# The order of GpSimd's step in the dense part of a graph-network kernel: gathers of edge rows ahead of x + c

## The chip, the cores and the metric

One core of a Trainium2 chip runs the whole kernel in one launch. The metric is the device time in microseconds (us). Times of the engines are read from one profiled execution. PE is TensorE's matmul, PEld its weight load, DVE is VectorE, ACT ScalarE, POOL GpSimd, SP SyncE.

## What is computed

Two layers of a graph network on 100,000 nodes of 128 numbers and 25,000 edges, in fp32:

```python
h = relu(layernorm(x))
k, q = h @ Wk, h @ Wq;  v = edge_attr_128 @ Wv              # 8 heads
att = segment_softmax(<k[src], q[dst]> + w * W_dis, dst)
he = segment_sum(v * att, dst)                              # 0 for nodes without edges
beta = sigmoid([he, h, he - h] @ W_beta)
he = beta * h + (1 - beta) * he
u = layernorm(he) * ln1_g + ln1_b
x = x + layernorm(relu(u @ W_ff1) @ W_ff2 + he)

h = relu(layernorm(x))
Wij = (ssp(edge_attr_32 @ w_f1 + b_f1) @ w_f2 + b_f2) * w
agg = segment_sum((h @ w_in + b_in)[dst] * Wij, src)
x = x + ssp(agg @ w_o1 + b_o1) @ w_o2 + b_o2                # ssp(0 @ w_o1 + b_o1) @ w_o2 + b_o2 is a constant row c
```

## The kernel before

There are two blocks of code with a barrier between them. The first holds the dense part, which the change touches. It computes, for all nodes, the result as if a node had no edges (he = 0 and agg = 0, so the second layer adds only the row c), and beside it, for the edges, the attention and its running sums, which it spills to DRAM. The second block corrects the rows of the nodes that have edges.

In the dense part the nodes run in 98 groups of 1024 (a tile of 128 partitions x 1024 numbers: four pairs of nodes, each pair interleaved). The edges run in 49 groups of 512, one for every two node groups. Each engine walks a list of pieces (`walk`): in step n a piece with lag l works on node group n - l (EACH) or, in every second step, on edge group (n - l)/2 (SPARSE). The order in the list is the order on the engine, and engines meet at semaphores only. After the first steps, eight steps make one round of a hardware loop.

What the steps of the prediction touch, by line:

- SP loads the nodes' x into one of four buffers (L493, after L684 and L558 of four groups before), loads the edges' indices and attributes (L473 to L477), spills, and stores the result (L500).
- POOL, in step n, before the change: `d_base`, x + c of group n - 2 (L558, 128 x 1024, out of place into `d_xc`, one of four buffers); then four of the eight gathers of an edge group's x rows (`f_gathers`, L543, issued by the helper at L451): tiles 0 to 3 in odd steps, 4 to 7 in even ones; then `d_products`, the product of the clipped x with the gate's row (L551), which waits for DVE's L684 of the same group.
- DVE, in step n, in order: the result y * rstd + (x + c) of group n - 5 (L754, eight instructions that read `d_y` and `d_xc`); in odd steps the edges' sums (L661, L664, L668) and flags (L610, L611, L617, L619), in even ones their divisors (L654); the gate's dots of group n - 1 (L694, L697, L701); in odd steps the running maxima (L633 to L641), in even ones the product k * q (L625); the residual, first half (L733); the gates (L707 to L716); the statistics of x (L676); the residual, second half (L733); the shift (L722, L724); a scan in odd steps (L647) or the normalising of gathered rows in even ones (L601); the clipped x of group n (L684) with its statistics (L687); the statistics of y (L744); and in odd steps the statistics of the eight gathered tiles (L187) with their small combining steps (L197 to L204).
- PE transposes (L928), multiplies up (L940) and down (L953) in two halves of a group, and has the edges' products between them: L892, L900 to L903, L908 and L909 (behind DVE's L625), L915 to L917. Its second L953 stands behind DVE's first L733, and DVE's second L733 behind that.
- In the second block POOL has products with a triangular mask (L1102) and DVE a scan (L1164), which the prediction looks at once.

Of the kernel before, what the change touches and what calls it, by code (L numbers as in the profile page):

```python
# [63 lines left out]
def walk(eng, ticks, pieces, parts=(1,), a_round=U, depth=5):  # L64

    last = max(lag for _, lag, _ in pieces)
    reach = max(lag + depth * kind.every for kind, lag, _ in pieces)
    first = -(-reach // a_round)  # L70
    rounds = (ticks - 1) // a_round

    def peeled(n):
        for kind, lag, step in pieces:
            if 0 <= n - lag < ticks and (n - lag) % kind.every == 0:
                step(At(0, (n - lag) // kind.every, 0, kind.slots, lambda c: c, lambda c, parts: 16 * parts * c))

    if rounds <= first:
        for n in range(ticks + last):
            peeled(n)  # L80
        return
    for n in range(first * a_round):
        peeled(n)
    with eng.Fori(first, rounds) as q:  # L84
        counts = {}
        for kind in dict.fromkeys(kind for kind, _, _ in pieces):
            per = a_round // kind.every
            turns = per // kind.slots
            low = -(reach // kind.every) - 1
            ones = {c: eng.snap(q * per + c) for c in range(low, per + 1)}  # L90
            sixteens = {(c, n): eng.snap(q * (16 * n * turns) + 16 * n * c)
                        for c in range(low // kind.slots, turns + 1) for n in parts}
            counts[kind] = (per, ones, sixteens)
        for m in range(a_round):
            for kind, lag, step in pieces:
                if (m - lag) % kind.every == 0:
                    per, ones, sixteens = counts[kind]
                    step(At(q, (m - lag) // kind.every, per, kind.slots, ones.__getitem__,
                            lambda c, n, table=sixteens: table[c, n]))
    for n in range(rounds * a_round, ticks + last):  # L100
        peeled(n)


EACH = Groups(1, U)
SPARSE = Groups(2, U)
ROUND = 8
# [8 lines left out]
def held(eng, passed, sem, value):  # L115


    if not isinstance(value, int):
        eng.wait_ge(sem, value)  # L119
        eng.sem_inc(passed, 1)  # L120
    elif value > 0:
        eng.wait_ge(sem, value)


def build(nc, x, x_pairs, attrT, fT, w_col, w_row, src_col, dst_col, next_col, src_row, dst_row,
# [7 lines left out]
    GROUPS = -(-N // RD)  # L133
# [15 lines left out]
    with ctx:  # L149
# [240 lines left out]
        def by_pair(tile):  # L390
            return tile.rearrange("p (q d t) -> p q d t", q=PAIRS, t=2)

        def by_node(tile):
            return tile.rearrange("p (q d t) -> p q t d", q=PAIRS, t=2)
# [55 lines left out]
        def gather(pool, to, dram, index, last_row, signal):  # L450
            pool.indirect_dma_start(to, None, dram, bass.IndirectOffsetOnAxis(ap=index, axis=0),  # L451
                                    bounds_check=last_row, oob_is_err=False).then_inc(signal, 16)
# [9 lines left out]
        with nc.Block() as block:  # L462
# [44 lines left out]
            @block.gpsimd  # L507
            def _(pool):
                pool.memset(ident[:], 0.0)
                pool.memset(upper[:], 1.0)  # L510
                pool.memset(head_of[:], float(D // HEADS) ** -0.5)
                pool.memset(head_to[:], 1.0)
                pool.memset(zeros[:], 0.0).then_inc(zeroed, 1)
                pool.iota(trash_i[:], pattern=[[P, T]], base=TRASH, channel_multiplier=1).then_inc(made, 1)
                pool.wait_ge(zeroed, 1)
                pool.affine_select(out=ident[:], in_=ident[:], compare_op=ALU.not_equal, fill=1.0, base=0,
                                   pattern=[[-1, P]], channel_multiplier=1).then_inc(made, 1)
                pool.affine_select(out=upper[:], in_=upper[:], compare_op=ALU.is_gt, fill=0.0, base=0,
                                   pattern=[[1, P]], channel_multiplier=-1).then_inc(made, 1)

                wide = D // HEADS
                pool.affine_select(out=head_of[:], in_=head_of[:], compare_op=ALU.is_ge, fill=0.0, base=0,
                                   pattern=[[-wide, HEADS]], channel_multiplier=1)
                pool.affine_select(out=head_to[:], in_=head_to[:], compare_op=ALU.is_ge, fill=0.0, base=0,
                                   pattern=[[1, P]], channel_multiplier=-wide).then_inc(made, 1)
                pool.wait_ge(made, 4)
                pool.affine_select(out=head_of[:], in_=head_of[:], compare_op=ALU.is_ge, fill=0.0, base=wide - 1,
                                   pattern=[[wide, HEADS]], channel_multiplier=-1)
                pool.affine_select(out=head_to[:], in_=head_to[:], compare_op=ALU.is_ge, fill=0.0, base=wide - 1,
                                   pattern=[[-1, P]], channel_multiplier=wide)  # L530
                pool.tensor_copy(trash[:], trash_i[:]).then_inc(made_too, 1)

                pool.wait_ge(c_dve, 5)

                def f_gathers(tiles_of_rows):
                    def step(a):
                        s, k = a.slot(2), a.slot(U)
                        if tiles_of_rows[0] == 0:
                            held(pool, pool_passed, f_loaded[k], a.landed(0, 5))
                            held(pool, pool_passed, f_xn_done, a.done(2))  # L540
                            held(pool, pool_passed, f_xd_out[a.slot(U, 2)], a.landed(2))
                        for i in tiles_of_rows:
                            gather(pool, f_x[:, s, i], x, f_idx[:, k, i // T, i % T:i % T + 1], N - 1, f_got[k])  # L543
                    return step

                def d_products(a):

                    s = a.slot(2)
                    held(pool, pool_passed, d_v_done, a.done())
                    held(pool, pool_passed, d_dot_done, a.done(2))  # L550
                    pool.tensor_tensor(by_pair(d_prod[:, s]), by_pair(d_v[:, s]), wb_b_pairs, ALU.mult).then_inc(d_prod_done, 1)  # L551

                def d_base(a):

                    k = a.slot(U)
                    held(pool, pool_passed, d_loaded[k], a.landed())
                    held(pool, pool_passed, d_out_done, a.done(U))
                    pool.tensor_tensor(d_xc[:, k].rearrange("p (q t d) -> p q t d", q=PAIRS, t=2), by_node(d_x[:, k]), c_b_pairs, ALU.add)\  # L558
                        .then_inc(d_xc_done, 1)

                walk(pool, GROUPS, [(EACH, 2, d_base), (SPARSE, 1, f_gathers((0, 1, 2, 3))), (SPARSE, 2, f_gathers((4, 5, 6, 7))),
                                    (EACH, 0, d_products)], (1, 5), ROUND)

            @block.vector
            def _(dve):
# [1031 lines left out]
```

## Time and profile before

| | us |
|---|---|
| median of 3 runs (lowest to highest) | 4136.14 (4132.23 to 4136.61) |
| the profiled execution | 4138.58 |
| its span, first to last instruction | 4136.9 |
| busy in the span: PE, PEld, DVE, ACT, POOL | 2864.7, 1952.1, 3007.1, 1854.6, 2140.1 |

From the page's costliest groups (line, engine, operation, shapes, count; busy us, mean ns of one; idle time just before them and what ended it):

```profile
L551 POOL TENSOR_TENSOR room<-room,wb_row 128x1024 f32<-128x1024 f32 x98 | 195.0, 1990 | 1176.1 <-DVE room L684 1176.1
...
L451 POOL DMA_INDIRECT room<-in_x_dram,room x392 | 410.3, 1047 | 104.2 <-issue 96.4
...
L733 DVE SCALAR_TENSOR_TENSOR room<-room,bank 128x128 f32<-128x128 f32 x784 | 219.2, 341 | 142.3 <-PE bank L953 142.3
...
L754 DVE SCALAR_TENSOR_TENSOR room<-room 128x128 f32<-128x128 f32 x784 | 299.3, 452 | 24.8 <-issue 24.7
...
L558 POOL TENSOR_TENSOR room<-room,c_row 128x1024 f32<-128x1024 f32 x98 | 233.8, 2386 | 0.0
```

How to read it: the dense part takes the first 2120 us or so of the span. `room` is one large SBUF tensor of which all working buffers are parts; `bank` is PSUM. So an instruction whose inputs are `room<-room` has all its tensor operands in SBUF, and one with `room<-room,bank` has one of them in PSUM. A line's instructions that follow one another closely are merged into one row of a timeline, with their count behind the x.

### The profile page before, as it was taken

To read this page: it belongs to the slowest core of one execution; us is meant where nothing else is said; L and a number is where in the kernel's file an instruction comes from. 1 tells how busy PE (TensorE), PEld (TensorE's weight loads), DVE (VectorE), ACT (ScalarE), POOL (GpSimd) and SP (SyncE) were. 2 spreads that over 40 slices of the span, in tenths; PEclk is the share of its full clock that TensorE was granted. 3 is DMA by queue.
4 is the path that set the end of the run, shared out by engine and by line. 5 is a ranking of instruction groups with operands and counts; after the bars stand their busy time and mean duration, and the time that the engine had idled before them with its cause. 6 is when DMAs were issued, how large, how long until landed. Compare 5 with 4: busy or idle time off the path is not lost. (4 is left out here: it accounts for less than half of the span.)

```text
span 4136.9 us, 50773 instructions
## 1 busy us (share of the span) xinstructions
PE 2864.7 (69%) x11374; PEld 1952.1 (47%) x11374; DVE 3007.1 (73%) x9721; ACT 1854.6 (45%) x4708; POOL 2140.1 (52%) x1733
## 2 busy tenths in 40 slices
PE   5677776676777667777774888888888886444443
PEld 3444444444444444444442767667667665222221
DVE  6999998988989899998985888777777772111111
ACT  4454444544444454454443555555555552222222
POOL 5444343334334344344320566666666666888887
PEclk9888888888878888887885666665665665555555
DMA  6522222222222222222212233333223321333333
GB/s 238 186 89 77 80 80 79 75 79 73 81 79 79 75 80 73 81 79 73 81 50 65 59 60 59 59 67 60 59 58 58 58 48 17 31 31 31 32 31 29
DMA packets 232545, 289.52 MB, mean 70 GB/s; under 512 B 119233, under 2 KB 145656, under 8 KB 229158
## 3 DMA queue, kind: packets, MB, share of 16 engines
q1 hardware_dynamic: 147078, 198.64, 15.8%
q0 software_dynamic: 81536, 62.76, 10.8%
q10 hardware_dynamic: 3744, 26.36, 1.6%
q14 instruction: 158, 1.29, 0.1%
q8 instruction: 29, 0.48, 0.0%
HBM read 153.61 MB, written 135.74 MB: 70 GB/s over the span
## 5 line engine op out<-in xcount | busy, mean ns | idle before, releaser
L551 POOL TENSOR_TENSOR room<-room,wb_row 128x1024 f32<-128x1024 f32 x98 | 195.0, 1990 | 1176.1 <-DVE room L684 1176.1
L953 PE MATMUL bank<-w_c,room 128*128 128x128 f32 x3136 | 547.3, 348 | 167.7 <-DVE room L733 167.7
L953 PEld LDWEIGHTS bank<-w_c,room 128*128 128x128 f32 x3136 | 525.8, 261 | 178.6 <-issue 178.6
L940 PE MATMUL bank<-room,w_g 128*128 128x512 f32 x784 | 464.3, 721 | 44.7 <-ACT room L850 44.4
L451 POOL DMA_INDIRECT room<-in_x_dram,room x392 | 410.3, 1047 | 104.2 <-issue 96.4
L858 ACT ACTIVATE room<-bank,z_bias 128x512 f32<-128x512 f32 x392 | 245.8, 677 | 428.5 <-PE bank L940 428.3
L928 PE MATMUL bank<-ident,room 128*128 128x128 f32 x784 | 155.1, 331 | 328.9 <-ACT room L842 328.9
L1511 PE MATMUL bank<-room 128*128 128x64 f32 (+1 forms) x1568 | 352.9, 399 | 0.0
L1145 POOL DMA_INDIRECT out_dram<-room x196 | 307.8, 1570 | 66.6 <-issue 58.6
L1123 POOL DMA_INDIRECT agg<-room x196 | 310.8, 1586 | 60.6 <-issue 54.7
L928 PEld LDWEIGHTS bank<-ident,room 128*128 128x128 f32 x784 | 103.6, 165 | 477.2 <-ACT room L842 388.2
L1511 PEld LDWEIGHTS bank<-room 128*128 128x128 f32 x1568 | 328.5, 308 | 0.0
L733 DVE SCALAR_TENSOR_TENSOR room<-room,bank 128x128 f32<-128x128 f32 x784 | 219.2, 341 | 142.3 <-PE bank L953 142.3
L842 ACT ACTIVATE room<-room 128x128 f32<-128x128 f32 x784 | 317.7, 494 | 0.0
L754 DVE SCALAR_TENSOR_TENSOR room<-room 128x128 f32<-128x128 f32 x784 | 299.3, 452 | 24.8 <-issue 24.7
L940 PEld LDWEIGHTS bank<-room,w_g 128*128 128x128 f32 x784 | 168.4, 239 | 222.6 <-issue 166.2
L1293 DVE SCALAR_TENSOR_TENSOR room<-room,ssp_b 128x512 f32<-128x512 f32 x49 | 36.8, 751 | 309.6 <-ACT room L1421 309.6
L187 DVE BATCH_NORM_STATS2 room<-room 128x6 f32<-128x128 f32 x1176 | 249.0, 277 | 5.0 <-POOL room L1088 1.7
L455 POOL DMA_INDIRECT out_dram<-room x196 | 196.5, 1003 | 91.6 <-POOL room L1110 45.9
L1088 POOL TENSOR_TENSOR room<-room 128x512 f32<-128x512 f32 x49 | 63.3, 1291 | 340.3 <-ACT room L1387 340.3
L558 POOL TENSOR_TENSOR room<-room,c_row 128x1024 f32<-128x1024 f32 x98 | 233.8, 2386 | 0.0
L451 POOL DMA_INDIRECT room<-agg,room x196 | 201.5, 1028 | 62.1 <-issue 60.9
(192 smaller groups left out, 6581.5 us busy)
## 6 DMA issues: line engine op xcount, KB each, us to landing
room<-in_x_pairs_dram SPq DMA_DIRECT2D x98, 512.0 KB, 4.8
out_dram<-room SPq DMA_DIRECT2D x98, 512.0 KB, 3.1
agg<-zeros ACTq DMA_DIRECT2D x25, 1024.0 KB, 6.4
room<-in_dst_row_dram SPq DMA_DIRECT2D x49, 256.5 KB, 4.1
room<-in_attrT_dram SPq DMA_DIRECT2D x49, 256.0 KB
xd_dram<-room SPq DMA_DIRECT2D x49, 256.0 KB, 3.0
q_dram<-room SPq DMA_DIRECT2D x49, 256.0 KB, 3.0
room<-q_dram SPq DMA_DIRECT2D x49, 256.0 KB, 2.8
```

Source lines behind the costliest of these rows:

```text
L187: last = dve.bn_stats(self.bn[:, s, j], src[:, j])
L451: pool.indirect_dma_start(to, None, dram, bass.IndirectOffsetOnAxis(ap=index, axis=0), bounds_check=last_row, oob_is_err=False).then_inc(s ...
L558: pool.tensor_tensor(d_xc[:, k].rearrange("p (q t d) -> p q t d", q=PAIRS, t=2), by_node(d_x[:, k]), c_b_pairs, ALU.add)\
L754: last = dve.scalar_tensor_tensor(d_out[:, k, j], node(d_y[:, s], j), d_rstdy[:, a.slot(U), j:j + 1], d_xc[:, k, j * D:(j + 1) * D], ALU.m ...
L842: last = act.activation(d_un[:, s, j], node(d_v[:, s], j), ACT.Identity, bias=d_nmt[:, s, j:j + 1], scale=d_t[:, s, j:j + 1])
L858: last = act.activation(d_rz[:, e * H2 + h], bank[:, D_Z + h], ACT.Relu, bias=z_bias[:, h:h + 1])
L928: last = pe.transpose(bank[:, D_TR, j * P:(j + 1) * P], d_un[:, s, e * T + j], ident[:])
L940: last = pe.matmul(bank[:, D_Z + h], w1_g[:, h * P:(h + 1) * P], d_unT[:, e], start=True, stop=True)
L953: last = pe.matmul(tiles(D_O)[:, j], d_rz[:, e * H2 + h, j * P:(j + 1) * P], w2_c[:, h], start=(h == 0), stop=(h == H2 - 1))
L1123: pool.indirect_dma_start(agg, bass.IndirectOffsetOnAxis(ap=b_agg_idx[:, k, j:j + 1], axis=0), b_tot[:, s, j], None, bounds_check=AGG_ROWS ...
L1145: pool.indirect_dma_start(out, bass.IndirectOffsetOnAxis(ap=c_lead[:, k, j:j + 1], axis=0), c_res[:, k, j], None, bounds_check=N - 1, oob_ ...
L1511: last = pe.matmul(tots[:, i, 0:w], b_eq[:, s, j * R + i * P:j * R + (i + 1) * P], b_xij[:, s, j, 0:w], start=(j == 0), stop=(j == T - 1))
```

## The change

In POOL's list of the dense part, `d_base` (x + c) moves from ahead of the gathers to behind them. The product L551 stays last in the step. No instruction is added or removed.

```diff
-                walk(pool, GROUPS, [(EACH, 2, d_base), (SPARSE, 1, f_gathers((0, 1, 2, 3))), (SPARSE, 2, f_gathers((4, 5, 6, 7))),
-                                    (EACH, 0, d_products)], (1, 5), ROUND)
+                walk(pool, GROUPS, [(SPARSE, 1, f_gathers((0, 1, 2, 3))), (SPARSE, 2, f_gathers((4, 5, 6, 7))),
+                                    (EACH, 2, d_base), (EACH, 0, d_products)], (1, 5), ROUND)
```

## Rows read from the trace of the kernel before

**Rows 1.** Windows, dense stage: stretch and its length, busy us by engine, clock, DMA.

```profile
300.00:2090.00 1790.00, 1272.00 (x4861) 786.03 (x4859) 1621.72 (x4630) 857.16 (x2151) 693.79 (x488) 0.83 0.24 78
```

**Rows 2.** Waits of 300 to 2090 us: who for whom, total us, times, longest.

```profile
PE bank L953 <- DVE room L733: 144.8, 40, 5.5
...
DVE room L733 <- PE bank L953: 110.4, 65, 4.9
...
PE bank L908 <- DVE room L625: 79.0, 40, 5.1
```

**Rows 3.** Timeline of POOL, two steps: start, length (us), instruction, [idle before <- releaser].

```profile
1226.60 1.99 POOL L551 TENSOR_TENSOR room<-room,wb_row 128x1024 f32<-128x1024 f32 x1 [13.37 <-DVE room L684]
1228.56 2.39 POOL L558 TENSOR_TENSOR room<-room,c_row 128x1024 f32<-128x1024 f32 x1
...
1233.78 1.33 POOL L451 DMA_INDIRECT room<-in_x_dram,room  x1 [0.30 <-issue]
...
1245.83 1.99 POOL L551 TENSOR_TENSOR room<-room,wb_row 128x1024 f32<-128x1024 f32 x1 [9.43 <-DVE room L684]
1247.78 2.38 POOL L558 TENSOR_TENSOR room<-room,c_row 128x1024 f32<-128x1024 f32 x1
1250.32 1.02 POOL L451 DMA_INDIRECT room<-in_x_dram,room  x1 [0.15 <-issue]
...
1254.26 1.00 POOL L451 DMA_INDIRECT room<-in_x_dram,room  x1 [0.30 <-issue]
```

**Rows 4.** Timeline of DVE, the same two steps.

```profile
1230.65 0.33 DVE L197 TENSOR_TENSOR room<-room 128x8 f32<-128x8 f32 x1
1230.90 0.16 DVE L198 TENSOR_TENSOR room<-room 128x8 f32<-128x8 f32 x1
...
1231.45 2.19 DVE L754 SCALAR_TENSOR_TENSOR room<-room 128x128 f32<-128x128 f32 x8
1233.56 0.67 DVE L654 TENSOR_TENSOR room<-room 8x512 f32<-8x512 f32 x1
...
1235.40 0.23 DVE L697 SCALAR_TENSOR_TENSOR room<-room,wb_nsum 128x8 f32<-128x8 f32 x1
...
1240.96 1.12 DVE L733 SCALAR_TENSOR_TENSOR room<-room,bank 128x128 f32<-128x128 f32 x4 [1.17 <-PE bank L953]
...
1248.21 4.02 DVE L754 SCALAR_TENSOR_TENSOR room<-room 128x128 f32<-128x128 f32 x8
1252.15 0.67 DVE L661 TENSOR_TENSOR room<-room,bank 128x512 f32<-128x512 f32 x1
...
1254.79 0.67 DVE L610 TENSOR_TENSOR room<-room 8x512 f32<-8x512 int32 x1
1255.39 0.67 DVE L611 TENSOR_TENSOR room<-room 8x512 f32<-8x512 int32 x1
```

**Rows 5.** Timeline of DVE in the first steps.

```profile
31.40 1.08 DVE L697 SCALAR_TENSOR_TENSOR room<-room,wb_nsum 128x8 f32<-128x8 f32 x1
```

**Rows 6.** Timeline of POOL in the first steps.

```profile
30.07 2.39 POOL L558 TENSOR_TENSOR room<-room,c_row 128x1024 f32<-128x1024 f32 x1
```

**Rows 7.** Timeline of DVE in the edge part.

```profile
2539.16 1.36 DVE L1164 TENSOR_TENSOR_SCAN room<-room 128x512 f32<-128x512 f32 x1
```

**Rows 8.** One line's instructions, 2539 to 2542 us: count, ns min/median/max, first and last start.

```profile
L1102 POOL TENSOR_TENSOR room<-room,upper x4: 446/448/1447, 2539.3 to 2541.6; 128x128 f32<-128x128 f32 x4
```

**Rows 9.** Timeline of PE, the two steps of rows 3.

```profile
1236.57 1.02 PE L908 MATMUL bank<-room,head_of 128*8 128x512 f32 x2 [0.66 <-DVE room L625]
...
1238.97 1.95 PE L953 MATMUL bank<-w_c,room 128*128 128x128 f32 x16
...
1262.41 3.75 PE L953 MATMUL bank<-w_c,room 128*128 128x128 f32 x16 [4.12 <-DVE room L733]
```

**Rows 10.** Timeline of DVE where a round of the loop begins.

```profile
1185.15 2.19 DVE L754 SCALAR_TENSOR_TENSOR room<-room 128x128 f32<-128x128 f32 x8 [3.12 <-issue]
```

**Rows 11.** Timeline of POOL where a round of the loop begins.

```profile
1177.12 1.99 POOL L551 TENSOR_TENSOR room<-room,wb_row 128x1024 f32<-128x1024 f32 x1 [13.20 <-DVE room L684]
```

## The prediction

> **What bounds the kernel now.** Core and clock first, then the windows by stage, the waits, and the timelines of POOL, DVE and PE over two steps. The change touches the dense part only, so the window from 300 to 2090 us is the one to read: VectorE (DVE) is busy 1621.72 of 1790.00 us, TensorE (PE) 1272.00, GpSimd (POOL) 693.79 [rows 1]. DVE's only long wait there is for PE's second down product, 110.4 us in 65 times, and that product in turn waits for DVE (L733) or stands behind L908, which waits for DVE (L625) [rows 2]. So the loop of a step goes DVE, PE, DVE; what DVE loses before L625 or before its first L733 is handed on whole. POOL mostly waits. Its work can only cost time through DVE, and it does.
>
> The kernel takes two kinds of step in turn. After an even step's clipped values (L684) DVE goes through L687 and L744 straight into the result, L754. After an odd step's it has the statistics of eight gathered tiles (L187) to do first. POOL does the same after both: product L551, x + c (L558), four gathers L451 [rows 3]. Look at the two L754 in rows 4. In the first, after an odd step, L558 is over and L754 takes 2.11 us up to the next instruction (1231.45 to 1233.56). In the second, after an even step, L754 begins at 1248.21 while L558 runs from 1247.78 to 1250.16, and takes 3.94 us (1248.21 to 1252.15): 1.83 us more [rows 3, 4]. L754 reads two operands from SBUF. L187, L687 and L744 read one, and run beside POOL undisturbed. Even a tiny two-operand instruction is held: L197 takes 0.33 beside the end of L558 where its twin L198 takes 0.16 [rows 4], and in the first steps L697, 0.23 otherwise, took 1.08 because L558 ran from 30.07 to 32.46 [rows 4 to 6]. The held instruction loses its overlap with L558 less 0.12 to 0.20 us (L754: 1250.16 - 1248.21 = 1.95 against 1.83; L697: 32.46 - 31.40 = 1.06 against 0.85).
>
> **The change, part by part.** The same instructions run; L558 and the four gathers change places. The new start of L558 is the end of L551 plus the gathers' block. That block is 5.10 us now, from the end of L558 (1250.16) to the end of the last gather (1254.26 + 1.00), of which 0.16 lies ahead of the first [rows 3]. The moved gathers' own waits (index rows landed, tile normalised, tile stored) concern transfers and work of at least a step before, and the gaps ahead of them read "issue" in rows 3, so I price them at nothing; were one to hold, L558 would stand behind it. The x + c row is read by L754 three steps later, so its delay of about 5 us is covered, and the input loads that wait for it are two steps off.
>
> *After an even step* (45 times: 98 groups, half of them even, less the first four before the edge work runs). L551 runs 1245.83 to 1247.82; L558 would start at 1247.82 + 5.10 = 1252.92 and end at 1255.30. L754 gains its 1.83, so L610 moves from 1254.79 to 1252.96 and L611 from 1255.39 to 1253.56. Both read two operands from SBUF (8 partitions x 512). That is a tie of 0.04 us, and either way costs the same: if L558 is first, L610 loses 1255.30 - 1252.96 - 0.16 = 2.18; if L610 is first, L558 starts near its end and L611 loses 2.1 to 2.25. I take 2.15: net +0.32 us a time. Bounds +0.15 (the larger head start, and L558 in at 1252.75) to +0.45.
>
> *After an odd step* (45 times, 8 of them where a round of the loop begins). L551 ends 1228.59; L558 is due at 1233.69. L197 gets its 0.15 back, so L754 starts at 1231.30, L654 runs 1233.41 to 1234.08, and L697 is due at 1235.25. L654 holds two SBUF operands when L558 arrives, so POOL waits: that POOL waits too is seen in the edge part, where one L1102, issued inside the scan L1164 (2539.16 to 2540.52, two operands), takes 1447 ns and its neighbours 446 to 448 [rows 7, 8]. L558 then runs from about 1233.95 to 1236.33, and L697 loses 1236.33 - 1235.25 - 0.16 = 0.92. Net +0.77, bounds +0.45 (L558 doesn't wait for L654: ends 1236.07) to +0.95. Today L697 runs free, with four gathers beside it. It isn't hidden by DVE's wait of 1.17 at 1240.96 [rows 4]: L625 comes just after L697, PE's L908 already waits 0.66 for L625, and L953 and that L733 follow on PE without a gap [rows 9].
>
> *Where a round begins*, DVE stands 3.12 us before L754 (1185.15) and POOL's L551 starts at 1177.12 [rows 10, 11]. L558 would come at 1177.12 + 1.99 + 5.10 = 1184.21 and end at 1186.59; L754, at 1185.00, loses 1.46; net +1.31, bounds +1.1 to +1.45.
>
> Sum: 45 x 0.32 = 14.4, 37 x 0.77 = 28.5, 8 x 1.31 = 10.5, together **+53 us**, bounds +32 to +66. The profiled execution took 4138.58 (span 4136.9), the median of the runs is 4136.14, 0.06% less. So 4191 on the profiled one, and **4189** against the median; 4168 to 4202 by the bounds.
>
> The rows show the held instruction finishing 0.12 to 0.20 us sooner than a full stop would let it, which is in the prices above. The Trainium skill (SBUF — State Buffer, "Who interferes with whom") says that a VectorE instruction with two SBUF inputs contends with a GpSimd instruction that reads SBUF, and that whichever issues first holds the shared pair for the whole instruction while the other fully blocks. It speaks against the change: moving L558 moves the block. Without the head start, and with L558 behind the whole of L654, it would give 45 x 0.50 + 37 x 1.07 + 8 x 1.43 = 73 us, about 4209.
>
> **The rivals.**
> - *Instructions on 8 partitions aren't held.* Then L610, L611 and L654 pass L558, the 1.83 is kept (45 x -1.83 = -82), and what remains after odd steps is L697: L558 from 1233.69 to 1236.07 gives 0.66 - 0.15 = 0.51 (37 x 0.51 = 19), plus 10.5: -53, **4083**, faster. The point that decides is whether L610 or L611 stretches to over 2 us. No row of the kernel before has an 8-partition instruction beside L558. Against it: the gather at 1233.78, which starts inside L654, takes 1.33 where its neighbours take 1.0 [rows 3, 4], so an 8-partition instruction does meet POOL. 8%.
> - *The loss after odd steps disappears in DVE's wait for PE.* Then only the 14.4 remain: **4150**. For it: the wait of 1.17. Against it: L908 waits for DVE [rows 2, 9]. 9%.
> - *PE's clock falls more often.* L953 takes 1.95 us in one place and 3.75 in another [rows 9], at a granted clock of 0.83 in the mean [rows 1]: its full level of 2.4 GHz and the half one of 1.2. The 3.75 stands behind an idle PE (4.12 us). After odd steps PE's wait before L908 grows from 0.66 to about 1.4 us. If L953 ran at the half level in all 37 of these, 37 x 1.7 = 63 us more: **4252**; in half of them 4220. 14%.
> - *The order doesn't bite*, because something else holds POOL so that L558 stays beside L754: **4136**. POOL takes its instructions in the order written and nothing of the gathers is late in rows 3. 5%.
>
> **How the numbers follow.** The forecast has 64%: 4189, from 4168 to 4202. The range must leave out no more than 2 in 10: it takes in the 4150 and half of the clock's case, 4148 to 4222, and leaves out the 8-partition case (8%), "no change" (5%) and the worse half of the clock's (7%). This kernel can be told from no change at about 0.2%, 8 us (4128 to 4144). Faster: 8%. Same: 5% and a little for losses smaller than the bounds, 7%. Slower: 85%.
>
> **What would show it.** In the profile after: L754 beside POOL's gathers at 2.1 us in even steps as in odd (if it stays at 3.9 the change didn't bite); L610 or L611 at some 2.3 to 2.8 us, one of the two, and not 0.67 (else the first rival); L697 at about 1.1 us after odd steps, L558 stretched beyond 2.39 us there; the first L754 of a round at about 1.8 us. The step from L684 to L684 longer by 0.3 after even steps and 0.8 after odd ones, with L733's wait for L953 about as before: if that wait shrinks instead, the second rival is right, and if it grows while L953 takes 3.5 us, the third. What would make me wrong outright is a place for L558 other than 7.1 us behind the start of L551: 0.5 us earlier it would meet only L668, which reads one operand from PSUM, for longer, and then still L610; and 1.5 us later it would be past L611, with only L697 left to hold.

## The result, and the profile after

The changed kernel takes 4362.66 us (median of 4 runs, 4348.50 to 4372.95), against 4136.38 for the kernel before (4132.23 to 4140.88): ratio 1.0544, 95% interval 1.0513 to 1.0576, so 226 us slower. The sign was forecast; the size, +53, was not, and 4362.66 lies far above the range (4148 to 4222). The profiled execution took 4372.95 (span 4371.2, +234.3 on before's 4136.9).

From the costliest groups of the page after (columns as in those of before):

```profile
L733 DVE SCALAR_TENSOR_TENSOR room<-room,bank 128x128 f32<-128x128 f32 x784 | 219.2, 342 | 231.5 <-PE bank L953 231.5
...
L754 DVE SCALAR_TENSOR_TENSOR room<-room 128x128 f32<-128x128 f32 x784 | 249.7, 392 | 25.1 <-issue 25.0
```

The groups by line of DVE, after (the same columns):

```profile
L611 DVE TENSOR_TENSOR room<-room 8x512 f32<-8x512 int32 x49 | 149.6, 3053 | 0.0
...
L654 DVE TENSOR_TENSOR room<-room 8x512 f32<-8x512 f32 x49 | 114.5, 2338 | 1.4 <-ACT room L812 1.4
...
L697 DVE SCALAR_TENSOR_TENSOR room<-room,wb_nsum 128x8 f32<-128x8 f32 x98 | 26.0, 266 | 3.5
```

These lines carry nearly the whole difference. Before, L611 stood at 33.0 us, L654 at 33.1, L697 at 24.0, L754 at 299.3, and L733 waited 142.3 for PE. So L754 gains 49.6; L611 loses 116.6 and L654 81.4; L697 and L701 together lose 5; and L733's wait for PE grows by 89.2. That is +243, of which the dense part's L197 gives some 6 us back, against +234.3 in the span. L611 and L754 had been forecast. L654 had been forecast free, L697 as the one that pays, and L733's wait as unchanged.

Two steps of POOL in the timeline after, the first behind an even step's clipped values, the second behind an odd step's (start, length, instruction, [idle before <- releaser]):

```profile
1236.60 1.99 POOL L551 TENSOR_TENSOR room<-room,wb_row 128x1024 f32<-128x1024 f32 x1 [13.65 <-DVE room L684]
...
1243.64 1.00 POOL L451 DMA_INDIRECT room<-in_x_dram,room  x1 [0.30 <-issue]
1244.67 2.39 POOL L558 TENSOR_TENSOR room<-room,c_row 128x1024 f32<-128x1024 f32 x1
...
1267.27 1.01 POOL L451 DMA_INDIRECT room<-in_x_dram,room  x1 [0.30 <-issue]
1268.30 2.39 POOL L558 TENSOR_TENSOR room<-room,c_row 128x1024 f32<-128x1024 f32 x1
```

DVE in the same two steps:

```profile
1238.98 2.17 DVE L754 SCALAR_TENSOR_TENSOR room<-room 128x128 f32<-128x128 f32 x8
...
1243.71 0.67 DVE L610 TENSOR_TENSOR room<-room 8x512 f32<-8x512 int32 x1
1244.32 3.29 DVE L611 TENSOR_TENSOR room<-room 8x512 f32<-8x512 int32 x1
...
1267.85 3.40 DVE L654 TENSOR_TENSOR room<-room 8x512 f32<-8x512 f32 x1
...
1272.41 0.23 DVE L697 SCALAR_TENSOR_TENSOR room<-room,wb_nsum 128x8 f32<-128x8 f32 x1
...
1279.48 1.12 DVE L733 SCALAR_TENSOR_TENSOR room<-room,bank 128x128 f32<-128x128 f32 x4 [2.76 <-PE bank L953]
```

The change was made as written: L754 is free after the even step (2.17 where [rows 4] had 4.02), and L558 starts 8.07 us behind L551's start (1244.67 - 1236.60; 7.1 was expected, but the moved gathers take longer beside L754). The reader is to look at L654. It starts at 1267.85, 0.45 us **ahead** of L558's recorded start. It doesn't make POOL wait: L558 takes its usual 2.39, and L654 takes 3.40 instead of 0.67, to 0.56 us past L558's end. So it stood through L558 and did most of its work behind it. L611 does the same: it starts 0.35 ahead and ends 0.55 past L558's end. L610, which started 0.96 ahead, ran free. L697, due to pay after odd steps, is at 0.23.

PE behind that odd step, and then the window over its second L953 (stretch and its length, busy us by engine, clock, DMA), after and, over the L953 of 1238.97 in [rows 9], before:

```profile
1273.50 1.02 PE L908 MATMUL bank<-room,head_of 128*8 128x512 f32 x2 [3.69 <-DVE room L625]
...
1276.53 2.92 PE L953 MATMUL bank<-w_c,room 128*128 128x128 f32 x16
```

```profile
1276.50:1279.40 2.90, 2.90 (x19) 2.78 (x17) 0.22 (x1) 1.00 (x3) 0.00 (x0) 0.65 0.00 0
```

```profile
1239.00:1241.00 2.00, 2.00 (x19) 1.88 (x18) 0.83 (x4) 1.27 (x5) 0.00 (x0) 1.00 0.00 0
```

In [rows 9] PE waited 0.66 for L625, and this L953 took 1.95 at a granted clock of 1.00. Now it waits 3.69, and L953 takes 2.92 at a granted clock of 0.65, between the half level of 1.2 GHz and the full one of 2.4. DVE's second L733 stands 2.76 for it. Over the dense stage:

```profile
300.00:2090.00 1790.00, 1293.98 (x4393) 788.54 (x4392) 1573.74 (x4165) 767.43 (x1933) 651.25 (x438) 0.75 0.22 71
```

The mean clock is 0.75 against 0.83 in [rows 1]. PE is busier by 22 us with 468 matmuls fewer in the same stretch.

Lengths of a step, from one L684 to the next in DVE's timeline (means over groups 10 to 97, in us; "wait" is L733's wait for PE):

| step | before | wait | after | wait | forecast | measured |
|---|---|---|---|---|---|---|
| after an even group | 23.53 | 0.84 | 24.12 | 0.66 | +0.32 | +0.59 |
| after an odd group | 19.34 | 1.33 | 24.25 | 3.71 | +0.77 | +4.91 |
| where a round begins | 25.89 | 4.27 | 27.81 | 4.85 | +1.31 | +1.92 |

With the forecast's counts that is 45 x 0.59 + 37 x 4.91 + 8 x 1.92 = 27 + 182 + 15 = 224 of the 234.3. Summed up in the timelines, the steps from group 10 on are 213 us longer and the ten before them 17.

### The profile page after: what moved, and what is told of

It reads as the page before. It is cut to its first block and busy times, and to the rows that moved or that the text cites. A ratio compares the mean times of both kernels' runs of the same rounds, so it can differ in the third digit from the quotient of the medians.

```text
span 4371.2 us, 50783 instructions
## 1 busy us (share of the span) xinstructions
PE 3051.2 (70%) x11374; PEld 2048.0 (47%) x11374; DVE 3148.7 (72%) x9721; ACT 1850.2 (42%) x4708; POOL 2177.7 (50%) x1733
## 3 DMA queue, kind: packets, MB, share of 16 engines
q14 instruction: 158, 1.29, 0.1%
## 5 line engine op out<-in xcount | busy, mean ns | idle before, releaser
L551 POOL TENSOR_TENSOR room<-room,wb_row 128x1024 f32<-128x1024 f32 x98 | 195.4, 1994 | 1364.6 <-DVE room L684 1364.6
L953 PE MATMUL bank<-w_c,room 128*128 128x128 f32 x3136 | 609.8, 376 | 124.6 <-DVE room L733 124.6
L953 PEld LDWEIGHTS bank<-w_c,room 128*128 128x128 f32 x3136 | 589.5, 289 | 135.7 <-issue 135.7
L940 PE MATMUL bank<-room,w_g 128*128 128x512 f32 x784 | 490.1, 758 | 37.5 <-ACT room L850 37.1
L451 POOL DMA_INDIRECT room<-in_x_dram,room x392 | 443.2, 1131 | 105.8 <-issue 90.9
L928 PE MATMUL bank<-ident,room 128*128 128x128 f32 x784 | 173.9, 362 | 329.2 <-ACT room L842 329.2
L733 DVE SCALAR_TENSOR_TENSOR room<-room,bank 128x128 f32<-128x128 f32 x784 | 219.2, 342 | 231.5 <-PE bank L953 231.5
L928 PEld LDWEIGHTS bank<-ident,room 128*128 128x128 f32 x784 | 115.1, 180 | 506.8 <-ACT room L842 397.0
L754 DVE SCALAR_TENSOR_TENSOR room<-room 128x128 f32<-128x128 f32 x784 | 249.7, 392 | 25.1 <-issue 25.0
L558 POOL TENSOR_TENSOR room<-room,c_row 128x1024 f32<-128x1024 f32 x98 | 235.0, 2398 | 2.5 <-DVE room L754 0.3
```

Source lines behind the costliest of these rows:

```text
L754: last = dve.scalar_tensor_tensor(d_out[:, k, j], node(d_y[:, s], j), d_rstdy[:, a.slot(U), j:j + 1], d_xc[:, k, j * D:(j + 1) * D], ALU.m ...
L928: last = pe.transpose(bank[:, D_TR, j * P:(j + 1) * P], d_un[:, s, e * T + j], ident[:])
L940: last = pe.matmul(bank[:, D_Z + h], w1_g[:, h * P:(h + 1) * P], d_unT[:, e], start=True, stop=True)
L953: last = pe.matmul(tiles(D_O)[:, j], d_rz[:, e * H2 + h, j * P:(j + 1) * P], w2_c[:, h], start=(h == 0), stop=(h == H2 - 1))
```

## The experiments

In the variants line numbers shift by up to four; the text names lines by their numbers in the kernel after, and the other number in brackets where a row has it. The kernel before ran again beside each set of variants: 4135.01 beside the two halves, the memset and the wait for L716, 4133.30 beside the others. Differences from before are taken from these; those between variants of the two sets are from their medians as they stand.

**The change in half of the steps.** x + c behind the gathers in POOL's odd steps only (they follow an even group's clipped values), then in the even ones only.

```diff
 # e1_odd_steps, in place of the walk of after
+ walk(pool, GROUPS, [(SPARSE, 1, f_gathers((0, 1, 2, 3))), (EACH, 2, d_base), (SPARSE, 2, f_gathers((4, 5, 6, 7))), (EACH, 0, d_products)], (1, 5), ROUND)
 # e2_even_steps, the same
+ walk(pool, GROUPS, [(SPARSE, 2, f_gathers((4, 5, 6, 7))), (EACH, 2, d_base), (SPARSE, 1, f_gathers((0, 1, 2, 3))), (EACH, 0, d_products)], (1, 5), ROUND)
```

> The gathers go first in odd steps only (behind the clipped values of an even group); in even steps x + c stays first. Theory (the port): L558, queued behind a gather, holds VectorE's two-operand instructions from some 0.7 us ahead of its own recorded start to its end. Then L754 is free (2.1 us instead of 3.9), L611 takes 3.1 to 3.3 us, and the step after an even group is 0.5 us longer in the mean: 45 x 0.55 = +25 us, about 4160 us (4145 to 4180), ratio 1.004 to 1.010. Rival (PE's clock is the whole loss, in whichever step): 4136 plus half of the 226 us, about 4250.

> The gathers go first in even steps only (behind the clipped values of an odd group). Theory (the port): L654 is held to 3.4 us, 2.7 more, every step after an odd group is some 5 us longer (port 2.6, and L733's wait for a slower L953 the rest), 1.9 at the head of a round: 37 x 5.1 + 8 x 1.9 = +204 us, about 4335 us (4290 to 4360). The two halves add up to the whole. Rival (PE's clock is the whole loss, in whichever step): about 4250.

Measured: odd steps alone 4199.29 (4190.68 to 4209.66; ratio 1.0154, interval 1.0130 to 1.0178), even steps alone 4332.05 (4328.94 to 4340.15; 1.0473, 1.0456 to 1.0491). DVE's groups by line in the first, and then in the second:

```profile
L732 DVE SCALAR_TENSOR_TENSOR room<-room,bank 128x128 f32<-128x128 f32 x784 | 219.2, 341 | 177.3 <-PE bank L952 177.2
L753 DVE SCALAR_TENSOR_TENSOR room<-room 128x128 f32<-128x128 f32 x784 | 213.9, 345 | 25.8 <-issue 25.7
L610 DVE TENSOR_TENSOR room<-room 8x512 f32<-8x512 int32 x49 | 149.6, 3052 | 0.0
```

```profile
L753 DVE SCALAR_TENSOR_TENSOR room<-room 128x128 f32<-128x128 f32 x784 | 335.5, 497 | 24.7 <-issue 24.4 <-ACT room L868 0.2
...
L732 DVE SCALAR_TENSOR_TENSOR room<-room,bank 128x128 f32<-128x128 f32 x784 | 219.2, 341 | 238.1 <-PE bank L952 238.1
...
L653 DVE TENSOR_TENSOR room<-room 8x512 f32<-8x512 f32 x49 | 114.7, 2341 | 1.4 <-ACT room L811 1.4
```

The first half makes L611 (L610) pay 116.6 for the 85.4 that L754 (L753) gains: +31, and L733 (L732) waits 35 longer for PE. The expectation of 4160 had the first term and not the second, so it missed. The second half is the expensive one: L654 (L653) pays 81.6, L754 (L753) 36 outside the loop and where a round begins, and the wait for PE grows by 96; its time lies in the range expected. The halves add to +64 + 197 = 261 against 226 for the whole, so they don't add up as expected. DVE's lines do: 31 + 118 = 149 against 148. The waits for PE don't: 35 + 96 = 131 against 89.

**Does L558 hold DVE before its start because it stands ready behind a gather?** Three kernels, all with the order of after. In the first a tiny memset stands between the last gather and L558. In the second L558 also waits for that memset's semaphore, so that it can't stand ready while the gather runs. In the third L558 waits for DVE's L716, some 7.6 us later.

```diff
 # e3_memset_between, in d_base ahead of L558 (d_pad: 128 x 8)
+ held(pool, pool_passed, d_pad_done, a.done(1))
+ pool.memset(d_pad[:], 0.0).then_inc(d_pad_done, 1)
 # e7_memset_and_wait: these two lines, and
+ held(pool, pool_passed, d_pad_done, a.done())
 # e4_base_behind_gates, in d_base ahead of L558, without the memset
+ nxt(pool, d_uvar_done, a, GROUPS)
```

> The changed kernel with one tiny write-only memset (128 x 8) between the gathers and x + c. Theory (L558 behind a gather takes the port early, while the gather is ending): behind the memset it takes it only at its start, so L654, which begins 0.45 us ahead, runs its 0.67 us, and L697 behind it is held to 1.1 us; after even groups L611 too goes first and L619 or L697 is held for about 2 us. 4136 + 37 x 0.8 to 2.4 + 8 x 1.3 = 4176 to 4235 us. Rival 1 (the end of the gather itself holds VectorE, L558 only follows): L654 at about 1.1 us, its 0.67 and the rest of the gather. Rival 2 (PE's clock alone): as after the change, 4363, with L654 still at 3.4.

Measured 4382.82 (4372.51 to 4389.90; 1.0590, 1.0572 to 1.0608): nothing is gained. POOL's timeline behind an odd step, and DVE's:

```profile
1271.20 1.00 POOL L452 DMA_INDIRECT room<-in_x_dram,room  x1 [0.30 <-issue]
1272.20 0.12 POOL L558 MEMSET room<- 128x8 f32 x1
1272.27 2.39 POOL L561 TENSOR_TENSOR room<-room,c_row 128x1024 f32<-128x1024 f32 x1
```

```profile
1271.78 3.44 DVE L657 TENSOR_TENSOR room<-room 8x512 f32<-8x512 f32 x1
```

L654 (L657) starts 0.49 ahead of L558 (L561) and is held as before, with an instruction between the gather and L558. The time is near that of the second rival, but a run below frees L654 and saves 196 us, so the clock is not the cause of the hold. The theory as worded for this run, that the hold comes with being next behind the gather, falls. What was left: it is enough that L558 is ready, though not next. The run with the wait tests that.

> As the run with the memset between the gathers and x + c, and x + c now also waits on a semaphore for that memset, so that it isn't queued while the last gather runs. Theory (an instruction that stands ready behind a gather holds the read before its recorded start; one that only becomes ready on an idle GpSimd holds it from its start): L654 and L611, which begin 0.4 us or more ahead, run their 0.67 us; L697 is then held to some 1.4 us after odd groups, and L619 or L697 after even ones: 4150 to 4290 us. Rival (the hold comes from the gathers' end, whatever stands behind them): L611 and L654 above 2.5 us, 4370 to 4390 us.

Measured 4186.82 (4172.83 to 4206.47; 1.0142, 1.0107 to 1.0178), 196 us less than with the memset alone. POOL and DVE behind an odd step:

```profile
1257.29 1.00 POOL L452 DMA_INDIRECT room<-in_x_dram,room  x1 [0.30 <-issue]
1258.30 0.12 POOL L558 MEMSET room<- 128x8 f32 x1
1258.91 2.37 POOL L562 TENSOR_TENSOR room<-room,c_row 128x1024 f32<-128x1024 f32 x1 [0.50 <-POOL room L558]
```

```profile
1257.87 0.67 DVE L658 TENSOR_TENSOR room<-room 8x512 f32<-8x512 f32 x1
...
1259.71 1.61 DVE L701 SCALAR_TENSOR_TENSOR room<-room,wb_nsum 128x8 f32<-128x8 f32 x1
```

In the hardware loop the wait costs POOL 0.38 to 0.51 us, and L654 (L658) runs in 0.67 beside the end of the gather. These rows alone don't decide: L654 starts 1.04 us ahead of L558's recorded start here, and so does not fall in the last 0.7 us. The steps outside the loop do, where POOL's gap is 0.09 us. DVE and POOL in one of them:

```profile
265.53 0.67 DVE L658 TENSOR_TENSOR room<-room 8x512 f32<-8x512 f32 x1
```

```profile
265.69 0.13 POOL L558 MEMSET room<- 128x8 f32 x1
265.90 2.55 POOL L562 TENSOR_TENSOR room<-room,c_row 128x1024 f32<-128x1024 f32 x1
```

L654 (L658) starts 0.37 us ahead and runs free, in all six such steps; five L611 that start 0.53 to 0.56 ahead run free too. With the memset alone, the 30 L654 that start 0.48 to 0.50 ahead and the 45 L611 that start 0.20 to 0.41 ahead are all held. So it is being ready that brings the early hold.

In the loop L558 (L562) takes hold at its start, and L697 (L701) pays, 1.61 where the forecast had 0.23 + 0.92. L611 runs free too (0.673 in the mean). This is close to the schedule that the prediction had priced for odd steps. Its time, near the forecast's 4189, is no proof of the sum: L697 pays 79 here and L619 20, L754 gains 68, and L733 waits 30 more for PE.

> The changed order, and x + c also waits until VectorE has finished the gates of the group (L716), so that it runs beside L676 (one SBUF operand) and L733 (one operand in PSUM). Theory (the port): no two-operand instruction meets L558, L754 and L654 take 2.1 and 0.67 us, and the time falls below the kernel before by 45 x (1.83 + 0.15) = 89 us: about 4047 us (4020 to 4090). Rival (the clock alone): near the kernel before, 4120 to 4150, as PE's gaps stay.

Measured **4033.33** (4031.89 to 4043.05; 0.9761, 0.9744 to 0.9778): 102 us under the kernel before, the fastest of all. POOL and DVE behind an even step:

```profile
1199.43 0.99 POOL L451 DMA_INDIRECT room<-in_x_dram,room  x1 [0.30 <-issue]
1207.98 2.39 POOL L559 TENSOR_TENSOR room<-room,c_row 128x1024 f32<-128x1024 f32 x1 [7.56 <-DVE room L717]
```

```profile
1200.10 0.67 DVE L612 TENSOR_TENSOR room<-room 8x512 f32<-8x512 int32 x1
...
1207.81 1.40 DVE L677 BATCH_NORM_STATS2 room<-room 128x6 f32<-128x256 f32 x4
1209.17 1.12 DVE L734 SCALAR_TENSOR_TENSOR room<-room,bank 128x128 f32<-128x128 f32 x4
```

L611 (L612) starts 0.32 us ahead of the last gather's end, as it did in after, and takes 0.67: the gather itself holds nothing. L558 (L559) then lies beside L676 (L677), which reads one operand, and L733 (L734), which has one of its two in PSUM; neither is longer than elsewhere. In the lines of this run L754 stands at 213.7 us, 85.6 less than before, and L733's wait for PE at 141.8.

**Reading or writing.** x + c is left out; in its place POOL writes zeros to the same tile. The result then lacks x + c.

```diff
 # e6_write_only
- pool.tensor_tensor(d_xc[:, k].rearrange("p (q t d) -> p q t d", q=PAIRS, t=2), by_node(d_x[:, k]), c_b_pairs, ALU.add)\
-     .then_inc(d_xc_done, 1)
+ pool.memset(d_xc[:, k], 0.0).then_inc(d_xc_done, 1)
```

> The changed order with x + c replaced by a memset of its result (it leaves out x + c: GpSimd writes SBUF there and reads nothing). Theory (the hold is on GpSimd's read): L611 and L654 at 0.67 us, L754 at 2.1, the time at that of x + c behind the gates, 4033 us (4020 to 4060). Rival (any GpSimd instruction behind the gathers holds VectorE, a write too): L611 and L654 above 1.5 us, time above 4136.

Measured 4052.28 (4048.28 and 4056.29; 0.9801, 0.9778 to 0.9824). DVE's groups by line:

```profile
L618 DVE TENSOR_SCALAR room<-room 8x512 f32<-8x512 f32 x49 | 38.9, 794 | 0.0
...
L653 DVE TENSOR_TENSOR room<-room 8x512 f32<-8x512 f32 x49 | 33.0, 674 | 1.4 <-ACT room L811 1.4
...
L610 DVE TENSOR_TENSOR room<-room 8x512 f32<-8x512 int32 x49 | 33.0, 672 | 0.0
```

L611 (L610) and L654 (L653) are free behind the same gathers, though the write starts inside them (L611 at 1205.69 for 0.67, the write at 1206.01). So it is L558's reading that holds them. Beside the write another instruction is lengthened: L619 (L618), a TENSOR_SCALAR of one operand, takes 0.794 where it took 0.415. These 18.5 us (38.9 - 20.4) are about the gap to the 4033 of the run before.

**How much of the loss is PE's clock?** Three more matmuls of V into the same bank ahead of L908, in the order of after, so that PE works while DVE is held.

```diff
 # e5_fill_pe, in f_logits ahead of L908
+ pe.wait_ge(f_kv_done, a.done())
+ for _ in range(3):
+     pe.matmul(bank[:, V_], wv_sb[:], f_attr[:, a.slot(U)], start=True, stop=True)
```

> The changed kernel; ahead of the logits of an edge group (L908), where TensorE now waits 3.7 us for VectorE's L625, it repeats the product for v three times (some 2.9 us of work into the same bank, not used). Theory (part of the loss is TensorE's clock falling behind a longer gap): L953 behind it runs in about 2.0 us instead of 2.9 to 3.6, L733's wait for it after odd groups goes from 3.7 to about 1.3 us: 35 x 2.4 = 84 us less, about 4280 us (4260 to 4320), and L611 and L654 stay at 3.3 and 3.4 us. Rival (the wait only follows from VectorE's being late): no change or slower, 4363 to 4400.

Measured 4313.52 (4292.22 to 4324.94; 1.0450, 1.0431 to 1.0469): 49 us less than after, with more work. PE behind an odd step whose L654 took 3.40:

```profile
1577.32 2.74 PE L908 MATMUL bank<-room,wv_sb 128*128 128x512 f32 x6
1581.59 1.02 PE L911 MATMUL bank<-room,head_of 128*8 128x512 f32 x2 [1.53 <-DVE room L625]
...
1583.98 1.95 PE L956 MATMUL bank<-w_c,room 128*128 128x128 f32 x16
```

PE's gap before L908 (L911) is 1.53, and L953 (L956) is back at 1.95. Of the 30 odd steps from group 21 on that don't begin a round, L733's wait was over 2.6 us in all 30 in after, in 3 before, and in 5 here. In sum the wait fell from 231.5 to 169.8. After even groups it rose from 0.66 to 1.31 a step, so the clock falls elsewhere instead, and the rest of the 89 us isn't given back.

## Why the prediction was wrong

**Right:** the sign. L754 is freed after even steps; L611, an instruction on 8 partitions, is held (3.29). That it was L611 that paid is partly luck: L558 started 8.07 us behind L551 and not 7.1, so L611 stood 0.35 us ahead of it and by the prediction's own account would have gone first. The rival of instructions on 8 partitions that aren't held is refuted by L611 and L654; that of the loss hidden in DVE's wait by the wait's growth; that of an order that doesn't bite by L754's 2.17.

**The term after odd steps failed, at the sentence "L654 holds two SBUF operands when L558 arrives, so POOL waits."** Forecast: POOL waits, L697 loses 0.92, net +0.77. Measured: L654 loses 2.73 in 30 of the 35 steps of the table (in the other five the last part of L754 loses 2.66), L697 loses next to nothing, L197 gains 0.15, and with PE's wait (+2.38) that makes 4.96, where the table has 4.91. The sentence rested on one L1102 that had waited for a scan [rows 7, 8]. Directly behind an indirect DMA, as L558 stands after the change, it was the exception. In the same trace of before, 125 us later, stand these rows of POOL and DVE:

```profile
2663.46 0.97 POOL L455 DMA_INDIRECT out_dram<-room  x1 [0.30 <-issue]
2664.45 2.21 POOL L1102 TENSOR_TENSOR room<-room,upper 128x128 f32<-128x128 f32 x4
```

```profile
2664.20 1.55 DVE L1213 TENSOR_TENSOR room<-room 128x4 f32<-128x4 f32 x1
```

L1213 takes 0.155 in the median of 2300 to 2700 us. Here it starts 0.25 ahead of L1102 and is held for 1.55. Counted from the two timelines of the kernel before: DVE instructions with two operands in `room` (scans left aside) that start within 0.7 us ahead of the recorded start of a reading GpSimd instruction, directly behind an indirect DMA, are 61, and 58 of them are stretched, 41 by over 1 us. Those that start within the last 0.7 us of an indirect DMA with another one behind it are 510, and none is stretched by over 0.02 us. The change moves L558 from behind L551 to behind an indirect DMA, and the price list had been read where L558 follows L551.

**The term after even steps was mis-sized.** L611 lost 2.62 (3.29 - 0.67), not 2.15, for the same reason: stopped 0.35 us ahead of L558's recorded start, it stood through all of L558 and ended 0.55 us after it. The head start is there (0.67 - 0.55 = 0.12); what the sum lacked are the 0.35 us ahead and a full 2.39 of L558 (0.35 + 2.39 - 0.12 = 2.62). Net of L754's gain and a wait shorter by 0.18 that is +0.59 instead of +0.32.

**Where a round begins**, L754 lost 1.49 in the mean of the eight (3.68 against the 2.19 of [rows 10]), as forecast (1.46); PE's wait added 0.58.

**The third rival came on top instead of in place.** It was priced at +63 beside the 53 of the held instructions, and PE's gap at 1.4 us. The gap became 3.69, as L654 lost 2.73, and L733's wait cost 89, of which 62 went where PE's gap was filled. A rival that hangs on the size of another term should have been tied to it: whatever widens PE's gap carries the clock's price with it.

The rule named in the prediction, from the Trainium skill (SBUF — State Buffer, "Who interferes with whom"), has two halves. That a VectorE instruction with two SBUF inputs contends with a GpSimd instruction that reads SBUF, and not with one that only writes it, agrees with the run that only writes: L654 0.674 in the mean there, 2.338 with the read in its place. That whichever issues first gets the pair doesn't agree by the recorded starts: L654 started 0.45 us ahead and was the one to wait (in the run with memset and wait it started 0.37 ahead and went first), so the 4209 worked out by it fell short as well. The measurement decides.

## What to carry to other kernels

Before a GpSimd instruction that reads SBUF is placed directly behind an indirect DMA, look in the trace for other such pairs, and price VectorE's two-operand instructions from those, not from places where GpSimd comes from a computing instruction: here the hold began about 0.7 us ahead of the recorded start of a GpSimd instruction that stood ready. Give such an instruction a semaphore that releases it where VectorE reads one operand from SBUF (and is not at a TENSOR_SCALAR, which was held too): that one wait turned +226 us into -102. And when a VectorE instruction is lengthened, follow what TensorE does in the gap: here the wait for TensorE that grew behind it cost as much as the held L654 itself, 89 against 81 us.

## What was not expected of the hardware

- A reading GpSimd instruction that stands ready behind an indirect DMA holds two-operand VectorE instructions ahead of its recorded start. In the first steps of after one that began 0.68 us ahead of L558 was held for the whole of it; L610, 0.96 ahead, ran free, as did a part of L754 that began 0.72 ahead. These are DVE's row and POOL's:

```profile
63.13 3.13 DVE L701 TENSOR_TENSOR room<-room 128x8 f32<-128x8 f32 x1
```

```profile
63.81 2.40 POOL L558 TENSOR_TENSOR room<-room,c_row 128x1024 f32<-128x1024 f32 x1
```

- The hold isn't always for the whole instruction. Of the 58 stretched in the kernel before, 14 ended 0.16 us ahead of L1102's recorded start, with 0.06 to 0.34 us lost.
- Whether a GpSimd instruction that stands ready stops VectorE ahead of its start, or its start is recorded late, these records can't tell. Why the one L1102 of [rows 8] waited for the scan, which started 0.16 us ahead of it, while L1213 at 0.25 ahead was held, is open.
- L619, a TENSOR_SCALAR with a single SBUF operand, is held as well where POOL's instruction falls beside it: 0.794 in the mean beside the write; in the run with memset and wait nine of the 49 take 2.5 to 2.7; against 0.415.
- The gathers themselves take longer beside VectorE's two-operand instructions: in after, 1.29 us beside L754 in the mean of 172, up to 2.18; in before, 1.31 beside L654 in the mean of 38; against 1.01 and 1.00 with no such instruction beside them. No run here prices that apart from the later L558.
- Why PE's clock, with its gap filled in odd steps, falls more often after even ones is open; no run was made for it.
